# Time warping: its blocks of rows two columns apart instead of three

### What does this kernel compute?

```python
        def _dtw_cost(D):
            row0 = jnp.cumsum(D[0])

            def row_step(prev_row, d_row):
                first = d_row[0] + prev_row[0]

                def col_step(left, inp):
                    d_ij, up, diag = inp
                    r = d_ij + jnp.minimum(jnp.minimum(up, left), diag)
                    return (r, r)
                _, rest = lax.scan(col_step, first, (d_row[1:], prev_row[1:], prev_row[:-1]))
                ...
        def _align_one(small, large):
            ...
            D = _pairwise_euclidean(small, large)
            R = _dtw_cost(D)
            i_idx, j_idx, valid = _backtrack(R, T_small, T_large)
            contrib = small[i_idx] * valid[:, None].astype(small.dtype)
            expanded = jnp.zeros((T_large, d), dtype=small.dtype).at[j_idx].add(contrib)
            return expanded
...
    x = x + _L1_xattn_ref(ctx_1024, _layernorm(x, axis=-1))
```

### What does the change do?

The offset between neighbouring blocks, LAG, goes from 3 to 2 slots, and SLOTS with it from 256 + 3 x 15 = 301 to 256 + 2 x 15 = 286. The matmul of slot t now waits for the scan of slot t - 2 where it waited for that of t - 3, and the distances are loaded into `d` at columns two apart from block to block. Nothing else is edited; all that uses LAG or SLOTS follows.

```diff
 KB = 16
 WB = S // KB
-LAG = 3
+LAG = 2
 SLOTS = S + LAG * (KB - 1)
 CH = 16
```

### Where does the old version spend its time?

How to read it: one execution, slowest core, us unless ns; L and a number is a source line. 1 busy time by engine, 2 the same in 40 slices (tenths; PEclk the granted TensorE clock), 3 DMA queues, 4 the chain that set the end, 5 groups by cost and what they waited for, 6 DMA issues and landing times. The chain is left out here.

```text
span 2589.9 us, 40039 instructions
## 1 busy us (share of the span) xinstructions
PE 2011.9 (78%) x13073; PEld 1624.0 (63%) x13073; DVE 1664.3 (64%) x5395; ACT 1115.9 (43%) x3119; POOL 1012.3 (39%) x955
## 2 busy tenths in 40 slices
PE   6985898699559948866999847777777778765996
PEld 4664797699538835555999835555555555544663
DVE  5764111588972258843111189999999999964773
ACT  3552232555221114431333246666666666641443
POOL 3310453200000046403555446666666666606430
PEclk9996899655779979967999966667667666567997
DMA  2111575410210012124464230000000000000112
GB/s 88 65 55 58 215 244 182 121 21 1 81 37 1 0 45 73 57 69 145 136 212 156 80 96 9 1 9 9 1 9 9 1 1 1 1 7 26 42 47 77
DMA packets 91587, 161.09 MB, mean 62 GB/s; under 512 B 18366, under 2 KB 69718, under 8 KB 83414
## 3 DMA queue, kind: packets, MB, share of 16 engines
q0 software_dynamic: 23808, 85.50, 9.6%
q1 hardware_dynamic: 67576, 73.06, 9.0%
HBM read 194.38 MB, written 33.33 MB: 88 GB/s over the span
## 5 line engine op out<-in xcount | busy, mean ns | idle before, releaser
L555 DVE MATCH_REPLACE8 l3a_left<-l3a_top,l3a_left 128x256 f32<-128x256 f32 x768 | 308.9, 410 | 0.0
L548 DVE MAX8 l3a_top<-l3a_left 128x8 f32<-128x256 f32 x768 | 286.0, 415 | 0.0
L365 POOL TENSOR_TENSOR l3a_prob<-l3a_expd,l3a_rest 128x512 f32<-128x512 f32 x128 | 162.5, 1270 | 230.3 <-ACT l3a_rest L445 230.0
L270 PE MATMUL l3a_psT<-all_ident,l3a_prob 128*128 128x128 f32 x512 | 123.5, 387 | 163.9 <-POOL l3a_prob L365 163.9
L288 PE MATMUL l3a_psO<-l3a_probT,l3a_vp 128*128 128x128 f32 x1024 | 216.0, 377 | 28.8 <-ACT l3a_probT L461 28.8
L288 PEld LDWEIGHTS l3a_psO<-l3a_probT,l3a_vp 128*128 128x128 f32 x1024 | 185.5, 271 | 81.7 <-ACT l3a_probT L461 48.3
L270 PEld LDWEIGHTS l3a_psT<-all_ident,l3a_prob 128*128 128x128 f32 x512 | 83.8, 196 | 186.6 <-POOL l3a_prob L365 186.1
L352 POOL TENSOR_TENSOR l3a_kept<-l3a_raw_sc,l3a_mone 128x512 f32<-128x512 f32 x128 | 163.3, 1276 | 49.1 <-ACT l3a_raw_sc L429 48.9
L1465 ACT ACTIVATE l2f_hT<-l2f_psH,l2f_wt 128x128 f32<-128x128 f32 x312 | 89.2, 369 | 216.3 <-PE l2f_psH L1397 216.3
L445 ACT ACTIVATE l3a_rest<-l3a_left,l3a_nmax 128x256 f32<-128x256 f32 x256 | 116.1, 502 | 151.5 <-DVE l3a_left L555 150.8
L932 POOL TENSOR_SCALAR l2a_xn<-all_x,l2a_nmean,all_rstd 128x256 f32<-128x256 f32 x16 | 8.8, 562 | 433.6 <-DVE all_rstd L106 433.6
(11 more groups left out here) (528 smaller groups left out, 4715.5 us busy)
## 6 DMA issues: line engine op xcount, KB each, us to landing
o_at<-l0a_oraw SPq DMA_DIRECT2D x16, 256.0 KB, 2.0
l0a_osum<-o_at SPq DMA_DIRECT2D x32, 128.0 KB
kv_at<-dtw_kv SPq DMA_DIRECT2D x8, 512.0 KB, 2.8
o_at<-l2a_oraw SPq DMA_DIRECT2D x16, 256.0 KB, 2.0
l2a_osum<-o_at SPq DMA_DIRECT2D x32, 128.0 KB
l2f_yb<-rows_y SPq DMA_DIRECT2D x8, 512.0 KB, 7.4
o_at<-l3f_oraw SPq DMA_DIRECT2D x16, 256.0 KB, 2.0
l3f_osum<-o_at SPq DMA_DIRECT2D x32, 128.0 KB
```

Source lines behind the costliest of these rows:

```text
L270: mm = nc.tensor.transpose(psT[u % 2][:, kc, e, :], prob[:, u % 4, e, kc * P:kc * P + P], ident[:])
L365: nc.gpsimd.tensor_tensor(prob[:, u % 4, :, :], expd[:, u % 2, :, :], rest[:, u % 2, :, :], ALU.subtract).then_inc(picked, 1)
L548: ins = nc.vector.max(top[:, e, eight], rows[:, e, :] if r else scores[:, e, :])
L555: ins = nc.vector.match_replace(out=rows[:, e, :], in_to_replace=top[:, e, eight], in_values=rows[:, e, :] if r else scores[:, e, :], imm_ ...
```

### What were the times without the change?

| | |
|---|---|
| measured time, median of 3 runs | 2587.84 us (2584.61 to 2589.24) |
| time of the profiled execution, and its span | 2591.72 us, 2589.9 us |
| mean granted clock of TensorE in it, share of full speed | 0.79 |
| busy: PE / DVE / ACT / POOL | 78% / 64% / 43% / 39% |
| forward recurrence (301 slots) | 501.4 to 656.0 us |
| `near` (L1989) and scan (L1994), busy | 55.8 us and 75.9 us |
| shift matmul (L1824), busy | 152.7 us, in 596 pieces for 298 slots |
| copy on ScalarE (L1934), busy | 77.9 us |

### What did the forecast say?

The prediction took VectorE to bound the recurrence before and the loop of scan and handover after; +28 us forward, less 3 us behind it, summed to +25.5 us, so 2613 us, range 2604 to 2623.

### Did it help?

The kernel now needs 1.1% more time.

The kernel takes 2612.51 us (median of 6 runs, 2609.65 to 2617.73) against 2587.28 us before (6 runs): +25.2 us, ratio 1.0106 with a 95% interval of 1.0092 to 1.012, that is 23.8 to 31.0 us.

A forecast was written before the change was run, and what follows sets the result against it.

The forecast's parts named there:

- VectorE set the pace before, and the handover was hidden: Forward recurrence before the change: VectorE never idle for long, 0.51 us a slot, 154.6 us for 301 slots; three slots hide the handover.
- The handover takes 1.00 to 1.05 us: Forward recurrence, block to block: 0.69 us to the copy's start, 0.26 copy, about 0.04 release; two slots leave only 0.77 us.
- TensorE's work of 0.51 us for a handover fits: Forward recurrence: TensorE's 153.3 us for 298 handovers, 0.51 us each, fits in the longer slot of 0.63 to 0.65 us.
- the closed loop: Forward recurrence: two slots take one scan, 0.25 us, plus one handover, 1.00 to 1.05 us, so 0.63 to 0.65 us a slot.
- TensorE's clock does not change the comparison: Forward recurrence: TensorE's clock is at its lower level, 0.50, already before the change.
- The narrower passes behind it give 3 us: Behind the recurrence, everything 5% narrower: 1.8 us saved on six passes over 16 rows, perhaps 1.2 us on narrow operations.
- The loads keep up: Forward recurrence: loads issue at 0.72 us each and are wanted every 1.28 us.
- The way to the other side: Forward recurrence: handover shortens to 0.77 us, slot stays 0.51 us, 15 slots and 3 us saved, 2577 us; chance of faster 0.04.

### Why was the prediction right?

The time was forecast at 2613 us and measured at 2612.5. The main cause of the slowdown: a handover from block to block (scan's end, a float32 matmul on TensorE, a copy on ScalarE, the next scan's start) takes 1.05 us; blocks three columns apart leave 1.28 us for it, blocks two apart 0.77 us, so VectorE now waits for the copy, 38.1 us in all against 0.8 us before. With the handover alone put back to three slots, in the narrow layout of the change, the kernel took 2579.1 us against 2587.5 us before and 2612.5 us with the change; with the handover alone cut to two slots in the old layout it took 2623.7 us.

| | slots | handover, slots | recurrence, us | us a slot | kernel, us |
|---|---|---|---|---|---|
| before | 301 | 3 | 154.6 | 0.514 | 2587.3 |
| the change | 286 | 2 | 185.3 | 0.648 | 2612.5 |
| narrow layout, three slots for the handover | 286 | 3 | 148.5 | 0.519 | 2579.1 |
| wide layout, two slots for the handover | 301 | 2 | 194.8 | 0.647 | 2623.7 |
| four columns apart | 316 | 4 | 162.7 | 0.515 | 2600.4 |
| the change, handover in one bfloat16 piece | 286 | 2 | 147.5 | 0.516 | 2570.7 |

Point by point:

- **VectorE set the pace before, and the handover was hidden.** Right. Its two instructions and the gaps between them make 0.51 us a slot, and a fourth slot for the handover left the slot at 0.515 us. TensorE was as good a candidate, busy for 0.51 us of each slot; but with that cut to 0.19 us by handing over in one bfloat16 piece, at two columns apart, a slot still took 0.516 us.
- **The handover takes 1.00 to 1.05 us.** Right, at the upper end: 0.68 us to the copy's start, 0.26 for the copy, and 0.10 to 0.11 us from its end to the scan, where 0.04 had been assumed. The slot came out at 0.648 us for 0.64, and the recurrence at 185.3 us for 183. That this term missed by no more than 2.3 us is partly luck. The usual handover was added up from 0.69, 0.26 and 0.04, which is 0.99 us and would have made 177 us of the recurrence; the 0.06 us that the release was set too low are 9 us over the 286 slots (0.06 / 2 each). What made up for most of it was the middle of a range whose upper end came from the first handover of the kernel before, with 0.74 us to the copy's start where the usual one takes 0.68.
- **TensorE's work of 0.51 us for a handover fits.** Right: two handovers take it 1.10 us out of 1.30. The slots do not come evenly, as the sum had them. Even and odd slots are two loops, each 1.30 us round, so the slots come in pairs, 0.51 and 0.79 us apart in the first of them and 0.54 and 0.75 in the middle of the recurrence. The mean is what the closed loop gives, (0.25 + 1.05) / 2 = 0.65 us, and 280 of 284 scans start 0.10 us after the end of their copy.
- **TensorE's clock does not change the comparison.** Right: it was granted 0.50, the lower of its two levels, 1.2 GHz, during the recurrence both before and after.
- **The narrower passes behind it give 3 us.** Right for VectorE's busy time, 90.08 to 87.10 us. The stretch itself gave 2.0 us (106.8 to 104.8); the missing 1.0 us is a longer wait for TensorE at the sums into x, 6.6 us after, 5.6 before.
- **The loads keep up.** Right, but for a trifle: the wait that counts is the one ahead of the first slot, 6.7 us before and 6.5 after. At slot 24, where a block's load is first needed, VectorE sat idle for 0.20 us where other such slots show 0.10 (0.46 us in the narrow layout with three slots for the handover).
- **The way to the other side**, a handover that shrinks to 0.77 us once TensorE is no longer packed, did not come: from the scan's end to the copy's start it took 0.68 us (median) both before and after, and in float32 the handover stayed at 1.05 us. Before the change too, TensorE started 297 of the 298 handovers within 0.08 us of the scan's end: it was busy, but nothing queued there. The run with one bfloat16 piece shows that the condition was the right one. There the handover is 0.66 us, the slot 0.51 us, and the kernel, which loses the lower bits of what is handed over, took 2570.7 us.

The terms sum to +28.7 us for a forecast of +25.5, and the medians say +25.2 with an interval of 23.8 to 31.0. That the forecast met the median to half a microsecond is partly luck: the stretches that the change does not touch moved by several microseconds between two profiled executions (-6.8 and -3.9).

### What carries over to other kernels?

In a pipeline of steps where step t needs what left step t - k, first add up the way round: the step itself and the handover, from end to start, with the release at each engine. The pace is the larger of the time that the busiest engine needs for a step, gaps included (0.51 us here), and that sum over k; here (0.25 + 1.05) / 3 = 0.43 us was hidden under it, and (0.25 + 1.05) / 2 = 0.65 was not. A smaller k saves the slots of filling the pipeline (15 of 301 here) and pays on every slot once the sum over k is the larger, so shorten the handover first; a larger k than hides it costs its slots and the wider tiles, +12.8 us here.

### What did the runs show of the hardware?

- A release costs different times by the pair of engines: about 0.03 us from `near` to the scan on VectorE, 0.06 us from VectorE to TensorE, 0.10 us from the end of ScalarE's copy to VectorE's scan.
- A 128x128 float32 matmul on one column runs as two loads and two matmuls, the second matmul 0.23 us behind the first at the clock of 0.50; from TensorE's start to the copy's start are 0.62 us. In bfloat16 it is one load of 104 ns and one matmul, and 0.23 us to the copy's start. The Trainium skill ("TensorE: Matmul & The Clock Gate", section "LDWEIGHTS (loading the stationary operand)") puts a load at its columns divided by 1.2 in ns, 107 for 128 columns, whatever the number of rows. The bfloat16 loads here agree with 104 ns; the float32 loads, shown at a median of 310 ns while they overlap matmuls, do not follow that figure.
- `near`, 128x16 down a column of `r`, took 185 to 186 ns in the two kernels of 301 slots, 189 to 190 ns in the three of 286 and 188 ns at 316. The 5 ns are 1.4 us over 286 slots; the cause was not looked for.
